# Two GAT layers: gather, softmax and weighted sum in one pass over spans of 13 groups

### Which function is being tuned?

```python
xs = (x @ Wl).reshape(n, HEADS, HID)
xd = (x @ Wr).reshape(n, HEADS, HID)
e = jax.nn.leaky_relu(xs[src] + xd[dst], NEG_SLOPE)
logits = jnp.einsum('ehc,hc->eh', e, att)
m = jax.ops.segment_max(logits, dst, num_segments=n)
alpha = jnp.exp(logits - m[dst])
denom = jax.ops.segment_sum(alpha, dst, num_segments=n)
alpha = alpha / (denom[dst] + SOFTMAX_EPS)
msg = alpha[:, :, None] * xs[src]
out = jax.ops.segment_sum(msg, dst, num_segments=n)
return out.reshape(n, HEADS * HID) + bias
```

### What was edited?

Each GAT layer becomes one pass. The 104 groups are cut into 8 spans of 13 groups. Gathered rows stay on chip in a ring of 25 groups, the transfers to and from DRAM go. As soon as a span's logits are there its softmax is made, and a state of the open target node (largest logit, sum) goes from span to span; what was summed for that node is rescaled. A group is weighed 17 steps after its logits were made, now on VectorE, which also sums source and target rows, makes the logits, does the softmax pieces of the span and adds the sums of every tile into one accumulator. The linear part of the leaky function comes from two more columns of the tables (rows of 130 numbers instead of 128). The transposed one-hot matrices are no longer transposed by TensorE: ScalarE makes them from target numbers that a DMA spreads over all partitions. The loops over groups in the GAT layers are written out in full. The masks are made per span, and the two extra weight columns are made once at the start. The diff, cut; the lines that it takes out of the GAT functions stand in the kernel above:

```diff
+SLOPE = 0.2
+GW = D + GHEADS
+SPAN = 13
+NSPAN = NG // SPAN
+ST = SPAN * G
+SR = GHEADS * ST
+LAG = SPAN + 4
+RING = 25
+AHEAD = 8
...
-        xs_table = [dram(f"xs_table{i}", (NPAD, D)) for i in range(2)]
-        xd_table = [dram(f"xd_table{i}", (NPAD, D)) for i in range(2)]
+        xs_table = [dram(f"xs_table{i}", (NPAD, GW)) for i in range(2)]
+        xd_table = [dram(f"xd_table{i}", (NPAD, GW)) for i in range(2)]
         agg_table = [dram(f"agg_table{k}", (NPAD + P, D)) for k in range(G)]
-        edge_rows = [dram(f"edge_rows{i}", (NG, P, G * D)) for i in range(2)]
-
-
...
-        winbuf = sb("winbuf", [P, SLOTS, G * D])
-        window = [winbuf[:, s, :].rearrange("p (k f) -> p k f", k=G) for s in range(SLOTS)]
+        winbuf = sb("winbuf", [P, SLOTS, G * GW])
+        window = [winbuf[:, s, 0:G * D].rearrange("p (k f) -> p k f", k=G) for s in range(SLOTS)]
+        wide_window = [winbuf[:, s, :].rearrange("p (k f) -> p k f", k=G) for s in range(SLOTS)]
+        ring = [buf[:, j * G * GW:(j + 1) * G * GW].rearrange("p (k f) -> p k f", k=G)
+                for buf, room in ((nodebuf[:, NPAD:], 18), (rowbuf, 7)) for j in range(room)]
-        ffT = [winbuf[:, 2 * i:2 * i + 2, :] for i in range(2)]
+        ffT = [winbuf[:, 2 * i:2 * i + 2, 0:G * D] for i in range(2)]
+        both = [sb(f"both{i}", [P, G, GW]) for i in range(2)]
...
 
             def gat(n, t):
+                ns = a_gat[n]
                 store_tables(t)
+
+                def fetch_rel(g):
+                    s = g % SLOTS
+                    reached(sp, ns.hotT_squared, g - SLOTS + 1)
+                    sp.dma_start(rel_along[s][:, :, :].rearrange("p k n -> p (k n)"),
+                                 rel_table[g * (G * P):(g + 1) * (G * P)].rearrange("(o e) -> o e", o=1)
+                                 .to_broadcast([P, G * P])).then_inc(ns.rel_landed[s].sem, 16)
+                for g in range(SLOTS):
+                    fetch_rel(g)
                 tables_in_dram(sp, t)
+                for g in range(NG):
+                    s = g % SLOTS
+                    firsts = load_firsts(SP, g)
+                    reached(sp, ns.z_ready, g - SLOTS + 1)
+                    for k in range(G):
+                        sp.dma_start(wide_window[s][:, k, :], xd_table[n][bass.ds(firsts[k], P), :]).then_inc(ns.window_landed[s].sem, 16)
+                    if g + SLOTS < NG:
+                        fetch_rel(g + SLOTS)
...
             def gat(n, t):
+                ns = a_gat[n]
                 tables_in_dram(pool, t)
+                for g in range(NG):
+                    slot = ring[g % RING]
+                    reached(pool, ns.msg_ready, g - RING + 1)
+                    reached(pool, ns.united, g - AHEAD + 1)
+                    for k in range(G):
+                        pool.indirect_dma_start(
+                            out=slot[:, k, :], out_offset=None, in_=xs_table[n][:, :],
+                            in_offset=bass.IndirectOffsetOnAxis(ap=src_idx[:, G * g + k:G * g + k + 1], axis=0)
+                            ).then_inc(ns.rows_landed[g % AHEAD].sem, 16)
 
...
             def gat(n):
+                ns, sm = a_gat[n], n_sm[n]
+                nc.scalar.activation(acc[:, 0, :], ones[:, 0:1].to_broadcast([P, NPAD]), ACT.Copy, scale=0.0).then_inc(s_zeroed, 1)
+
+                def square_along(g):
+                    act.wait_ge(ns.rel_landed[g % SLOTS].sem, ns.rel_landed[g % SLOTS].base + 16 * (g // SLOTS + 1))
+                    reached(act, ns.z_ready, g - 1)
+                    nc.scalar.activation(hotT[g % 2][:, :, :], rel_along[g % SLOTS][:, :, :], ACT.Square, bias=lane[:, :],
+                                         scale=-1.0).then_inc(ns.hotT_squared.sem, 1)
+
+                def hotT_of(g):
+                    act.wait_ge(ns.hotT_squared.sem, ns.hotT_squared.base + g + 1)
+                    nc.scalar.activation(hotT[g % 2][:, :, :], hotT[g % 2][:, :, :], ACT.Relu, bias=ones[:, 0:1],
+                                         scale=-1.0).then_inc(ns.hotT_ready.sem, 1)
+
+                def span_tops(c):
+                    act.wait_ge(sm.shifted.sem, sm.shifted.base + c + 1)
+                    nc.scalar.activation(shifted, shifted, ACT.Exp).then_inc(sm.exp_ready.sem, 1)
+                    if c > 0:
+                        act.wait_ge(sm.gap_ready.sem, sm.gap_ready.base + c)
+                        nc.scalar.activation(gap[:, :], gap[:, :], ACT.Exp).then_inc(sm.gap_exp.sem, 1)
+
+                def span_alphas(c):
+                    act.wait_ge(sm.alpha_up.sem, sm.alpha_up.base + c + 1)
+                    reached(act, ns.msg_ready, SPAN * (c - 1))
+                    nc.scalar.copy(alpha[c % 2][:, :], psT[0][:, 256:256 + SR]).then_inc(sm.alpha_ready.sem, 1)
+
+                for g in range(2):
+                    square_along(g)
+                    hotT_of(g)
+                for step in range(NG + LAG):
+                    m = step + 1 - LAG
+                    if step + 2 < NG:
+                        square_along(step + 2)
+                    if 0 <= m < NG:
+                        squares(ns, dst_rel_of, G, *divmod(m, SLOTS))
+                    if step + 2 < NG:
+                        hotT_of(step + 2)
+                    if 0 <= m < NG:
+                        hot_from_squares(ns, G, *divmod(m, SLOTS))
+                    if span_at(step, 2) is not None:
+                        span_tops(span_at(step, 2))
+                    if span_at(step, 4) is not None:
+                        span_alphas(span_at(step, 4))
...
+            def attention_columns():
+
+                dve.wait_ge(s_wts, 16 * len(weight_loads))
+                for l in range(2):
+                    for at in (0, GW):
+                        link(V.tensor_tensor(leaky[0][:, 0, :], Wsd[l][:, at:at + D], att[l][:, :], ALU.mult))
+                        link(V.tensor_reduce(Wsd[l][:, at + D:at + GW], leaky[0][:, 0, :].rearrange("p (h c) -> p h c", c=GC), AX.X, ALU.add))
+                        V.tensor_scalar(Wsd[l][:, at + D:at + GW], Wsd[l][:, at + D:at + GW], SLOPE, None, ALU.mult)
+                    link(V.tensor_scalar(att[l][:, :], att[l][:, :], 1.0 - SLOPE, None, ALU.mult))
+
...
             def gat(n, zeroed):
...
+                ends_f, ends_b, end_open = alongs[0:1, 0:SR], alongs[0:1, 128:128 + SR], alongs[0:1, 268:270]
+                from_left, from_right = alongs[0:SR, 256:257], alongs[0:SR, 257:258]
+                tops, parts_kept = alongs[0:1, 260:262], alongs[0:1, 264:266]
+                rowlog = psT[0][0:SR, 0:P]
+
+                def unite(g):
+                    dve.wait_ge(ns.rows_landed[g % AHEAD].sem, ns.rows_landed[g % AHEAD].base + 16 * G * (g // AHEAD + 1))
+                    dve.wait_ge(ns.z_ready.sem, ns.z_ready.base + g + 1)
+                    V.tensor_tensor(both[g % 2][:, :, :], ring[g % RING], psZ[g % 2][:, :, 0:GW], ALU.add).then_inc(ns.united.sem, 1)
+
+                def rate(g):
+                    dve.wait_ge(ns.united.sem, ns.united.base + g + 1)
+                    V.scalar_tensor_tensor(leaky[g % 2][:, :, :], both[g % 2][:, :, 0:D], 0.0,
+                                           att[n][:, :].unsqueeze(1).to_broadcast([P, G, D]),
+                                           ALU.max, ALU.mult).then_inc(ns.rated.sem, 1)
+
+                def reduce(g):
+                    dve.wait_ge(ns.rated.sem, ns.rated.base + g + 1)
+                    V.tensor_reduce(raw[g % 2][:, :, 0:GHEADS], leaky[g % 2][:, :, :].rearrange("p k (h c) -> p k h c", c=GC),
+                                    AX.X, ALU.add).then_inc(ns.summed.sem, 1)
+
+                def logit(g):
+                    c, j = divmod(g, SPAN)
+                    dve.wait_ge(ns.summed.sem, ns.summed.base + g + 1)
+                    V.tensor_tensor(logits[c % 2][:, :].rearrange("p (h j) -> p j h", h=GHEADS)[:, G * j:G * (j + 1), :],
+                                    raw[g % 2][:, :, 0:GHEADS], both[g % 2][:, :, D:GW], ALU.add).then_inc(ns.logit_ready.sem, 1)
+
+                def weigh(m):
+                    c, j = divmod(m, SPAN)
+                    if j == 0:
+                        dve.wait_ge(sm.alpha_ready.sem, sm.alpha_ready.base + c + 1)
+                    reached(dve, ns.sums_ready, m - 1)
+                    V.tensor_tensor(msg[m % 2][:, :, :].rearrange("p k (h c) -> p k h c", c=GC),
+                                    ring[m % RING][:, :, 0:D].rearrange("p k (h c) -> p k h c", c=GC),
+                                    alpha[c % 2][:, :].rearrange("p (h j) -> p j h", h=GHEADS)[:, G * j:G * (j + 1), :]
+                                    .unsqueeze(3).to_broadcast([P, G, GHEADS, GC]), ALU.mult).then_inc(ns.msg_ready.sem, 1)
+
+                def adder(m):
+                    if not 0 <= m < NG:
+                        return lambda k: None
+                    firsts = load_firsts(DVE, m)
+
+                    def add(k):
+                        if k == 0:
```

(149 more changed lines are left out.)

377 lines of the change are left out of this document (131 added, 246 removed).

### What did one profiled run look like?

One profiled execution on the slowest core, in us unless ns is written; L12 is line 12 of the kernel. 1 busy time (PEld: TensorE's weight loads), 2 busy tenths in 40 slices (PEclk: granted clock), 3 DMA queues, 4 the chain that ended last, 5 costly groups with the idle time before them and its releaser, 6 DMA issues.

```text
span 3835.8 us, 66458 instructions
## 1 busy us (share of the span) xinstructions
PE 2477.8 (65%) x13454; PEld 2063.7 (54%) x13454; DVE 2124.9 (55%) x5564; ACT 1434.1 (37%) x3390; POOL 2552.2 (67%) x2317
## 2 busy tenths in 40 slices
PE   3666666647777778766666466666665575777777
PEld 3555555535666666544444355444444463666666
DVE  2222222224676664456666676466666875777774
ACT  2232233214665552311111277111111693666662
POOL 4888888853777771077777456677776473777771
PEclk8555555558999996855555588555555797999996
DMA  9666666653555551155555354555554363555551
GB/s 208 103 104 106 104 103 105 106 100 111 156 153 152 152 153 31 35 155 151 154 152 152 104 144 130 155 153 152 151 152 139 102 172 101 157 156 156 155 157 42
DMA packets 615384, 501.02 MB, mean 131 GB/s; under 512 B 141447, under 2 KB 507541, under 8 KB 614805
## 3 DMA queue, kind: packets, MB, share of 16 engines
q1 hardware_dynamic: 488853, 309.29, 28.1%
q0 software_dynamic: 126464, 190.97, 23.6%
HBM read 392.49 MB, written 106.59 MB: 130 GB/s over the span
## 4 chain that ended last, share of the span: by engine, by line
POOL 22%; issue 15%; DVE 7%; PE 6%; DMA 5%; DVEq 2%; ACT 1%; SPq 1%; POOLq 0%; ACTq 0%
POOL rowbuf L512 21%; PE psA L1219 3%; DMA rowbuf<-xs_table,idx 3%; DVE nodebuf L854 2%; DMA rowbuf<-kv_table,idx 1%; DVEq L277 1%; PE psQ L1355 1%; DVE prod L960 1%; DVE nodebuf L860 1%; POOL nodebuf L533 1%; PE psA L1317 0%; DVE msg L932 0%; DVE hot L864 0%; PE psA L1378 0%; DVEq L854 0%
## 5 line engine op out<-in xcount | busy, mean ns | idle before, releaser
L1201 PE MATMUL psQ<-winbuf,hotT 128*128 128x128 f32 x4160 | 850.0, 368 | 463.4 <-ACT hotT L620 397.9
L512 POOL DMA_INDIRECT rowbuf<-xs_table,idx x832 | 825.9, 993 | 376.0 <-issue 242.3
L1201 PEld LDWEIGHTS psQ<-winbuf,hotT 128*128 128x128 f32 x4160 | 731.2, 265 | 627.7 <-issue 358.9
L512 POOL DMA_INDIRECT rowbuf<-kv_table,idx x832 | 806.9, 970 | 324.7 <-issue 240.8
L620 ACT COPY hotT<-psT 128x512 f32<-128x512 f32 x520 | 304.8, 586 | 1776.2 <-PE psT L1191 1762.7
L525 POOL DMA_INDIRECT agg_table<-rowbuf,place x416 | 658.5, 1583 | 170.5 <-issue 119.1
L1219 PE MATMUL psA<-hot,msg 128*128 128x128 f32 x3328 | 594.1, 292 | 190.1 <-DVE msg L932 131.1
L1191 PE MATMUL psT<-ident,hot 128*128 128x128 f32 x2080 | 465.7, 366 | 258.1 <-DVE hot L842 255.4
L1219 PEld LDWEIGHTS psA<-hot,msg 128*128 128x128 f32 x3328 | 465.8, 196 | 265.8 <-DVE nodebuf L860 127.5
L1191 PEld LDWEIGHTS psT<-ident,hot 128*128 128x128 f32 x2080 | 338.2, 189 | 318.4 <-issue 223.4
L591 ACT ACTIVATE hot<-iota,dst_rel 128x128 f32<-128x128 f32 x1456 | 465.7, 388 | 56.2 <-PE psA L1219 54.1
(11 more groups left out here) (190 smaller groups left out, 2578.7 us busy)
## 6 DMA issues: line engine op xcount, KB each, us to landing
winbuf<-q_table SPq DMA_DIRECT2D x832, 64.0 KB
winbuf<-xd_table SPq DMA_DIRECT2D x832, 64.0 KB
edge_rows<-rowbuf SPq DMA_DIRECT2D x208, 256.0 KB, 2.0
rowbuf<-edge_rows SPq DMA_DIRECT2D x208, 256.0 KB, 2.8
nodebuf<-in_src SPq DMA_DIRECT2D x104, 256.0 KB, 3.6
winbuf<-in_x SPq DMA_DIRECT2D x416, 64.0 KB
rowbuf<-kv_table,idx POOLq DMA_INDIRECT x832
rowbuf<-xs_table,idx POOLq DMA_INDIRECT x832
```

The source lines that it names most:

```text
L512: pool.indirect_dma_start(out=rows[s][:, k * width:(k + 1) * width], out_offset=None, in_=table, in_offset=bass.IndirectOffsetOnAxis(ap=id ...
L1201: last = mm(psQ[par][:, k * D:(k + 1) * D], hotT[par][:, k, :], window[s][:, k, :], start=True, stop=True)
```

### What were the times without the change?

| what | us |
|---|---|
| median of 3 runs (3824.41 to 3847.22) | 3834.97 |
| the profiled execution's own time | 3838.02 |
| its span | 3835.8 |
| TensorE busy | 2477.8 (65%) |
| VectorE busy | 2124.9 (55%) |
| ScalarE busy | 1434.1 (37%) |
| GpSimd busy | 2552.2 (67%) |

### Did it help?

New time over old: 0.924, so faster.

The kernel after takes 3546.31 us (median of 4 runs, 3544.97 to 3550.32), beside 3841.09 us for the kernel before in the same comparison: a ratio of 0.924, with an interval of 0.9205 to 0.9274, 295 us less. Forecast were 3565 us, 3460 to 3690.

What follows compares the result with a forecast made beforehand. GpSimd's gather was taken as the bound: 551 us plus 55 us behind it make 606 us per GAT layer instead of 747, saving 282 us in two layers, less about 10 us given back: 3565 us, range 3460 to 3690.

Steps and rivals of the forecast that it cites:

- GpSimd bounds the gather and goes on doing so: GAT gather stretch: 104 groups in 534 us, 5.13 us each, set by GpSimd's four indirect DMAs; the change leaves this bound.
- the new pace at 5.3: GAT gather with softmax and mixing beside it: 5.3 us per group, 551 us per layer.
- VectorE has no room to spare: VectorE beside the GAT gather: 4.9 us of work per group with few other waits, just under GpSimd's 5.13.
- 4.05: VectorE per group without softmax: four passes of 0.69 us, four adds of 0.283 and one small sum, about 4.05 us.
- What stays behind the last gather, 55 us: End of each GAT layer: 17 steps of about 2.2 us and the last span's softmax, some 18 us: 55 us.
- Masks and weight columns: Ahead of the first norm: making masks and the new weight columns gives back about 10 us of the saving.
- 606 us per layer: Each GAT layer after the change: 551 us of gathering plus 55 us behind it, 141 us less than before.
- 747 us: Each GAT layer before: 534 us gathering, 54 softmax, 149 mixing and 10.2 fold, one after the other.
- The saving forecast: Whole kernel: 282 us saved in both GAT layers, about 10 us given back; 270 us in all.

### Why was the prediction right, and where it was off?

**The main cause.** The time fell because the softmax and the mixing (weighing the gathered rows and summing them by target) no longer stand behind the gather but beside it, and the gather, bound by GpSimd, hardly gets longer. Before, 214.8 us of each GAT layer came after the last gather; after, 57.7 us; the gather itself went from 539.2 to 543.1 us. That order is the cause and not the lighter work: with all work as in the kernel after, except a small rescaling left out and most sums taken over other rows, but with the mixing put behind the gather, the kernel took 3944 us, 101 us more than the kernel before beside it. Which engine does the work counts too: with the weighing put back on GpSimd, between the gathers, the kernel took 3715 us, 169 more.

**GpSimd bounds the gather and goes on doing so: right.** The prediction had 5.13 us per group, four indirect DMAs of 0.99 us with 0.3 us of issue each, and put the new pace at 5.3. It is 543.1 / 104 = 5.22 us, and was 539.2 / 104 = 5.18 before: the stretch that the 5.13 came from begins 6.8 us behind the first gather. That 5.3 came so near is in part luck, as it was put above GpSimd's pace because VectorE was thought to be full. With the weighing put back on GpSimd the gather grew by 78 us with 81 weighings of 1.07 us in it, so each instruction there is paid for. That VectorE took over this weighing is therefore part of the gain.

**VectorE has no room to spare: this step missed.** The prediction filled it to 4.9 of 5.13 us per group by adding durations. The trace shows it waiting for rows 1.4 us per group in the mean, and 1.1 us in the steps that also weigh; of 5.22 us these take 4.1, other waits included. In steady work a step looks like this (timeline of VectorE in the kernel after; start, duration):

```profile
2154.20 0.70 DVE L972 TENSOR_TENSOR both<-rowbuf,psA 128x520 f32<-128x520 f32 x1 [1.68 <-DMA rowbuf<-xs_table,src_idx]
2154.81 0.69 DVE L996 TENSOR_TENSOR msg<-nodebuf,alpha 128x512 f32<-128x512 f32 x1
2155.41 0.28 DVE L1013 TENSOR_TENSOR nodebuf<-nodebuf,psQ 128x128 f32 x1
2155.61 0.69 DVE L976 SCALAR_TENSOR_TENSOR leaky<-both,att 128x512 f32<-128x512 f32 x1
2156.22 0.28 DVE L1013 TENSOR_TENSOR nodebuf<-nodebuf,psQ 128x128 f32 x1
2156.41 0.68 DVE L982 TENSOR_REDUCE raw<-leaky 128x8 f32<-128x512 f32 x1
2157.01 0.28 DVE L1013 TENSOR_TENSOR nodebuf<-nodebuf,psQ 128x128 f32 x1
2157.20 0.16 DVE L988 TENSOR_TENSOR logits<-raw,both 128x8 f32<-128x8 f32 x1
2157.42 0.29 DVE L1013 TENSOR_TENSOR nodebuf<-nodebuf,psQ 128x128 f32 x1
2159.18 0.70 DVE L972 TENSOR_TENSOR both<-nodebuf,psA 128x520 f32<-128x520 f32 x1 [1.47 <-DMA nodebuf<-xs_table,src_idx]
```

A pass of 0.69 us lets the next start after 0.60, an add of 0.28 after 0.20: nine instructions are done in 3.5 us, not 4.05. With one more pass of 0.69 us per group these waits fell from 299 to 187 us in two layers and VectorE kept up; with three it became the slower engine (3709 us).

**What VectorE does cost the gather was not in the prediction at all.** VectorE operations with two operands in SBUF, here the rating (the pass that multiplies by the attention vector) and the weighing, draw out the gathers that start while they run. In the first layer 82 of the 416 gathers start with at least 0.15 us of one of the two still to run, and carry 21.4 of the 23 us that all take beyond 0.945 us each; the 49 that start in a reduction carry none. One more pass of that kind lengthened the gathers of the first layer from 416.6 to 430.3 us of GpSimd and the kernel to 3585 us; a pass of equal length with one operand, to 420.4 us, while the gathers that started in the added pass itself kept 0.945 us; with the rating's second operand read from PSUM they took 404.4 us and the kernel 3527 us. The page of the Trainium skill "SBUF — State Buffer", section "Who interferes with whom", says that a VectorE instruction with two SBUF inputs contends with a GpSimd instruction that reads SBUF, and that a reduction doesn't contend. By that rule the rating and the weighing can hold up the gathers, which read their row numbers from SBUF; the trace agrees (1.35 us for a gather that starts 0.15 us into a rating, 0.945 for those that start in a reduction). The effect is small here and partly old: the one-hots and the attention products of the kernel before did it too, with 412.7 us for its 416 gathers.

**What stays behind the last gather, 55 us: right.** It is 57.7 and 58.2 us, and a step of one weighing and four adds 2.3 us where 2.2 was put.

**Masks and weight columns: this step missed too.** They were to give back some 10 us ahead of the first norm; up to the first GAT gather 0.3 us were lost. That 16 us came back in all is another thing: 4.6 us between the layers, where the stores of the wider tables take longer, and 11 us behind the second layer. That last part has the same operations in both kernels. Its 416 gathers took 974 ns instead of 958 in the mean, 6.7 us in all: 39 of them instead of 24 start with at least 0.15 us of VectorE's multiplication of rows by scores still to run, which has two operands in SBUF, and these carry 11.0 us beyond 0.945 each instead of 5.0. Why they meet more often, and the other 4 us, stay open; the same stretch took 668 to 679 us in the profiled executions of the six variants.

Together: 606 us per layer was forecast, and 600.8 and 602.4 came. A layer of the kernel before was put at 747 us and takes 753.9 and 755.4, as the rows added up begin behind the first gather; so a layer saved 153 us and not 141. The saving forecast was 270 us, and 295 us was measured.

### What carries over to other kernels?

When a stretch is bound by one engine's own instructions, the others' waits in it are room: ask first which work behind it could be laid there, and what it needs to be cut into pieces (here spans with a carried state, and a ring long enough for one span's delay). Measure that room from start to start of consecutive instructions, not by their durations, and keep the new work off the bounding engine. What runs beside GpSimd's indirect DMAs, above all when one of them starts, should read at most one operand from SBUF where it can.

### What did the runs show of the hardware?

- A GpSimd gather of 128 rows takes 0.945 us beside an idle VectorE, a reduction, or an operation that reads one of two operands from PSUM. If it starts while VectorE runs an operation with two operands in SBUF it takes longer, the more of that operation is left: with 0.45 us of a rating left in the mean, 0.30 us longer. The longest took 1.63 us. If such an operation begins only behind a gather's start, it mostly adds nothing (0.94 us for a gather that starts 0.19 us ahead of a rating).
- The table stores took longer with rows of 520 bytes than with rows of 512. Transfers by line (count, KB, median us from issue to landing), in the kernel before

```profile
xs_table<-rowbuf SPq DMA_DIRECT2D x12, 256.0 KB, 2.2
xd_table<-rowbuf SPq DMA_DIRECT2D x12, 256.0 KB, 2.5
```

and after

```profile
xs_table<-rowbuf SPq DMA_DIRECT2D x12, 260.0 KB, 3.2
xd_table<-rowbuf SPq DMA_DIRECT2D x12, 260.0 KB, 4.5
```

The bytes grew by 1.6%, the times by 1.0 and 2.0 us; no run took this apart, so the cause stays open. Between the layers, where these stores stand, 4.6 us were lost.
